# Four matmuls over the identity ahead of TensorE's first work, and the router's bias split moved earlier

**Profile.** The page is one execution under the profiler, slowest core; times in us unless marked ns, Lnnn a source line. Parts: engine busy times, 40 slices in busy tenths (PEclk is TensorE's granted clock), DMA queues, the critical chain, the costliest instruction groups (busy, mean ns, idle before and its releaser), DMA issues.

```text
span 309.3 us, 7379 instructions
## 1 busy us (share of the span) xinstructions
PE 294.7 (95%) x2164; PEld 258.4 (84%) x2165; DVE 206.2 (67%) x768; ACT 176.9 (57%) x331; POOL 159.4 (52%) x184
## 2 busy tenths in 40 slices
PE   1999989999999999999999999999999999999996
PEld 1566767778779776888889999999999999988885
DVE  4656789776757768495854666666666666546876
ACT  2697478747855364733234777777777777433230
POOL 6200306657646575747640177777777777760000
PEclk9999999999999999999999999999999999999999
DMA  7922125101111110101332233333333331008972
GB/s 195 334 74 73 35 70 172 55 9 52 38 43 33 39 45 26 63 19 54 114 119 55 54 103 103 99 100 104 113 89 93 102 98 61 29 3 229 293 226 69
DMA packets 32086, 28.48 MB, mean 92 GB/s; under 512 B 3991, under 2 KB 28704, under 8 KB 32064
## 3 DMA queue, kind: packets, MB, share of 16 engines
q1 hardware_dynamic: 27520, 19.73, 23.1%
q0 software_dynamic: 4544, 8.47, 8.2%
HBM read 15.63 MB, written 13.47 MB: 94 GB/s over the span
## 4 chain that ended last, share of the span: by engine, by line
PE 87%; DVE 6%; ACT 3%; DMA 2%; POOL 1%; issue 1%; SPq 0%; DVEq 0%
PE ps L1128 11%; PE ps L915 11%; PE ps L917 11%; PE ps L916 11%; PE ps L1064 9%; PE ps L979 9%; PE ps L952 7%; PE ps L966 5%; PE ps L1107 3%; PE ps L1000 3%; PE ps L934 2%; ACT prob L427 2%; PE ps L938 2%; DMA smalls<-small 2%; DVE nmax L608 1%; PE ps L930 1%
## 5 line engine op out<-in xcount | busy, mean ns | idle before, releaser
L390 POOL DMA_INDIRECT ybuf<-yrow,yid x78 | 77.1, 989 | 41.3 <-DVE yrow L844 21.3
L369 POOL DMA_INDIRECT xbuf<-xrow,pos x64 | 63.4, 990 | 21.0 <-issue 18.0
L834 DVE TENSOR_TENSOR ehid<-esil,ps 128x512 f32<-128x512 f32 x39 | 26.8, 687 | 33.8 <-ACT esil L536 33.7
L915 PE MATMUL ps<-gT_hi,w_slot 128*128 128x256 f32 x156 | 47.2, 303 | 0.1
L501 ACT ACTIVATE sil<-ps 128x512 f32<-128x512 f32 x32 | 19.1, 598 | 47.0 <-PE ps L917 46.9
L917 PE MATMUL ps<-gT_hi,w_slot 128*128 128x256 f32 x156 | 43.9, 282 | 0.0
L916 PE MATMUL ps<-gT_lo,w_slot 128*128 128x256 f32 x156 | 43.9, 281 | 0.0
L1128 PE MATMUL ps<-w_dn,ehid 128*128 x312 | 41.3, 275 | 0.2 <-issue 0.2
L547 ACT ACTIVATE w_slot<-w_parts 128x1024 fp32r x39 | 41.0, 1052 | 0.4 <-issue 0.4
L536 ACT ACTIVATE esil<-ps 128x512 f32<-128x512 f32 x39 | 23.3, 597 | 28.5 <-PE ps L917 27.2
L1128 PEld LDWEIGHTS ps<-w_dn,ehid 128*128 128x128 f32 x312 | 38.3, 192 | 0.5 <-issue 0.4
(11 more groups left out here) (140 smaller groups left out, 574.0 us busy)
## 6 DMA issues: line engine op xcount, KB each, us to landing
xg<-xbuf SPq DMA_DIRECT2D x39, 130.0 KB
raw<-wall SPq DMA_DIRECT2D x10, 256.0 KB, 2.8
xrow<-ybuf SPq DMA_DIRECT2D x8, 256.0 KB, 5.4
xbuf<-padrow SPq DMA_DIRECT2D x15, 130.0 KB, 2.9
out<-x_all SPq DMA_DIRECT2D x7, 256.0 KB, 4.2
x_all<-x SPq DMA_DIRECT2D x3, 512.0 KB, 7.2
w_dn<-wall SPq DMA_DIRECT2D x1, 1280.0 KB, 8.3
ybuf<-yrow,yid POOLq DMA_INDIRECT x78, 2.3
```

The source lines that it names most:

```text
L369: pl.indirect_dma_start(out=xbuf, out_offset=bass.IndirectOffsetOnAxis(ap=pos[:, g, n:n + 1], axis=0), in_=xrow[k][b % 2][:, tile, :], in_ ...
L390: pl.indirect_dma_start(out=ybuf, out_offset=bass.IndirectOffsetOnAxis(ap=yid[q][:, k:k + 1], axis=0), in_=yrow[q][:, k, :], in_offset=Non ...
L915: pe.matmul(dst, a_lo, b_hi, start=True, stop=False)
```

**Old kernel.**

| what | value |
|---|---|
| time, median of 3 runs (lowest to highest) | 311.74 us (311.44 to 312.01) |
| the profiled execution, own time | 311.09 us |
| its span in the trace | 309.3 us |
| TensorE matmul busy | 294.7 us, 95% |
| VectorE busy | 206.2 us, 67% |
| ScalarE busy | 176.9 us, 57% |
| GpSimd busy | 159.4 us, 52% |
| chain that ended last | TensorE 87%, VectorE 6%, ScalarE 3%, DMA 2%, GpSimd 1%, issue 1% |
| granted TensorE clock, 0 to 4 us and 4 to 8 us | 1.00 and 1.00 of full speed |

**Reference program.**

```python
def layer(x):                                   # x: 4 x 1024 x 128
    h = layernorm(x)
    K, Q, V = h @ Wk.T, h @ Wq.T, h @ Wv.T
    s = where(causal, Q @ K.T / sqrt(128), -inf)
    x = x + softmax(s) @ V

    h = layernorm(x).reshape(4096, 128)
    shared = sum(ffn(h, sw1[i], sw2[i], sw3[i]) for i in range(2))
    logits = h @ router_w.T + expert_bias        # 8 experts
    rw, sel = top_k(logits, 2)
    combine = einsum(softmax(rw), one_hot(sel, 8))
    return x + (sum(combine[:, e:e+1] * ffn(h, w1[e], w2[e], w3[e]) for e in range(8)) + shared)

def ffn(x, w1, w2, w3):                          # hidden size 256
    return silu(x @ w1.T) * (x @ w3.T) @ w2.T
```

**Patch.** TensorE, ahead of everything else, waits for the identity (which GpSimd makes) and multiplies the identity with four copies of itself side by side, 512 columns, four times into PSUM bank 3; nothing reads the result. VectorE's `bias_split` (five dependent operations on 1x32 values) moves from behind the seventh query tile to before the first row maximum.

```diff
@@ VectorE, ahead of the loop over query tiles
             ve.wait_ge(S["const"], 1)
             own.link(ve.tensor_copy(count[:, 0, :], region0[:]))
+            bias_split()
             row_max(0)
             after(ve, "pow1", 2)
             shift_1(1)
@@ VectorE, in the loop over query tiles
                     if k == 6:
                         shift_1(b + 2)
-                if n == 6:
-                    bias_split()
                 if 2 <= n <= NX + 1:
                     weight_rest(n - 2)
@@ TensorE, its first work
+            pe.wait_ge(S["ident"], 1)
+            for _ in range(4):
+                pe.matmul(bank(3), ident[:], ident[:].unsqueeze(1).broadcast_to([P, 4, P]), start=True, stop=True)
             pe.wait_ge(s_small, 16)
             pe.matmul(bank(6, C), wq_t, wk_t, start=True, stop=True).then_inc(S["mm"], 1)
-            pe.wait_ge(S["ident"], 1)
             fill(0, 0)
             fill(0, 1)
             after(pe, "mt", 0)
```

**Forecast.** TensorE was taken to bound the kernel, with the chain hanging on something else as well in two places. 311.74 - 0.6 - 0.92 = 310.2 us, taken as 310.3 for small losses, between 309.7 and 311.3.

**Outcome.** Faster: a run takes 0.68% less time than it did.

| kernel | median | lowest to highest | runs |
|---|---|---|---|
| before | 311.88 us | 311.44 to 312.38 | 6 |
| after | 309.75 us | 309.64 to 309.89 | 6 |

The ratio is 0.9932, with a 95% interval of 0.9919 to 0.9944: 2.1 us less (1.7 to 2.5). The two profiled runs lie closer together: 311.09 us with a span of 309.3 before, 309.75 us with a span of 308.0 after. That is a difference of 1.3 us, and the 0.8 us between the two numbers is the question of this study.

The account below looks back on a forecast made before the run.

Parts of the forecast that it names:

- The bias split: On the chain from 37.26 to 38.18 us, ahead of a row maximum and exponential TensorE awaits; moving it saves 0.92 us.
- The split costs nothing in its new place: Before the first row maximum it takes 0.73 us of VectorE idle time; nearly all of both gains should stay.
- The passes: At TensorE's start: last transpose ends near 9.1 us instead of 9.39, four products 0.34 us sooner; some 0.6 us in all.
- The way to slower: Passes at 1062 ns an instruction end near 10 us, first products 2.1 us late: 312.9 us; slower by over 0.2%: 0.05.
- The lead stays: After the bias split's old place the chain is mostly TensorE's, which keeps a lead; no size given.

**Why the prediction was right, and where it was short.**

The kernel became faster by 2.1 us in one comparison and by 1.8 in a second one, because two things left the path: the bias split, worth 0.91 us in the profiles, and TensorE's products at half pace at the start, worth 0.9 us on the average of the profiles. The forecast was 310.3 us, between 309.7 and 311.3; the measured 309.75 lies at its low end.

**The bias split, reckoned at 0.92 us: right.** VectorE made its five operations right ahead of the row maximum for which the eighth tile's exponential, and behind it TensorE, waited. In the three profiles with the split in its old place it is 23.09 to 23.10 us from the second tile's exponential to the eighth's, in the five with it moved 22.18 to 22.19: 0.91 us, in every profile. With the split moved alone the median fell by 0.67 us (interval 0.3 to 1.1), which holds the 0.91.

**The split costs nothing in its new place: right.** The first row maximum moved from 12.10 to 12.45 us, but the second exponential still came 0.50 us earlier (16.45 to 15.95), and the chain of waits reaches it through TensorE and ScalarE, with no row maximum on the way.

**The passes, reckoned at 0.6 us: the mechanism right, the size too small.** The reckoning was that the four passes over the identity use up TensorE's slow start, so that the last transpose ends 0.3 us sooner and the products behind it take 0.34 us less. TensorE starts at half pace: 512-column instructions 0.85 us apart, then 0.43. The passes move that stretch into the time when TensorE waited for the first loads: with them the pace rose somewhere from 5.1 to 7.5 us in three profiles, and the first product instruction took 667 to 677 ns; in the five profiles without them it still took 944 to 1193 ns at 9.1 to 9.5 us. So the rise does not come at a fixed time of the execution; it came sooner where TensorE had worked on 512-column matmuls since 1.55 us. Against the profile that the forecast was read from, 0.6 us was about right: the second exponential came 0.50 and 0.64 us sooner in the two profiles of after (transposes ending 0.07 and 0.29 us sooner, products 0.35 us shorter in both). But the length of the slow stretch was taken from that one profile of before, where the four product instructions behind the transposes cost 2.16 us. That profile was a favourable one: its run took 311.09 us, and of 41 timed runs of before only 2 were faster. A second profile of the same program had those products at half pace throughout, 3.34 us for the four, and the second exponential at 17.36 instead of 16.45 us. Over the five profiles without the passes that exponential starts at 16.95 us on average (16.45 to 17.58), over the three with them at 16.05 (15.81 to 16.38): 0.9 us, and the passes alone made the median 0.98 us faster (interval 0.6 to 1.4). The term was mis-sized by about 0.3 to 0.4 us; 0.91 and 0.9 add up to 1.8 us. (With the split already moved, the passes brought 1.4 us by the medians, 311.18 to 309.78; whether the excess over 0.98 is more than scatter is not shown.) The sum had also put together two runs that do not match: it took 0.6 us, read from a run of 311.09 us, from a median of 311.74.

The Trainium skill, "TensorE: Matmul & The Clock Gate", Part 1, says that the throttled state is the default which activity releases, and that one kernel shows a different number of slow matmuls from run to run. The traces agree with both: the pace rose only after TensorE had begun to work, by 7.5 us with the passes and not before 9.1 us without them; and one of the four product instructions took 1062 ns in one profile of before, all four 991 to 1062 in another. Why the end of the slow stretch moves, no run here shows.

**The way to slower, passes that end near 10 us and a kernel at 312.9: did not come, and was reckoned wrongly.** It took an instruction's duration, 1062 ns, for the distance between the starts of two; matmuls overlap, and the distance was 0.85 us. In the profile where the passes were slow nearly to the end, the first real product came at 8.08 us instead of 6.57, and the second exponential was still no later than in before's favourable profile (16.38 against 16.45 us).

**Two other causes were tried.** That TensorE's first instructions cost something whatever their size: with one matmul of a single column in place of the passes, the transposes stayed at 462 ns instead of 327 and the time at 310.78 us. That the small weights often land late: in the second profile of before, whose second exponential came 0.91 us later, they landed 0.31 us earlier than in the first. One thing stays open: with the split moved, no passes, and the transposes put ahead of the product of the small weights, the median was 310.58 us, 0.60 us below the split alone; what that order gained, its one profile does not show.

**The lead stays.** From the eighth exponential to the last addition the eight profiles have 266.49 to 266.90 us, on average 266.76 with the split moved and 266.60 with it in its old place: of the 0.91 us at most some 0.2 us was given back later, less than the profiles of one kind differ among themselves.

**What to carry to other kernels.**

Where an engine starts slowly and waits for its first data, work in that wait whose result nothing reads can take the slow stretch off the path, and also the part of the spread that comes with it. Its cost is reckoned from the distance between its instructions (0.85 us at the slow pace here), not from their duration (1062 ns). In two of the three profiles with the passes they outlasted the wait for the small weights and stood on the chain themselves; whether fewer passes would gain more, no run shows. A time read from one profile is one draw: look at where the profiled run lies among the timed ones before a term of the sum is taken from its start. Small dependent operations on an engine with a low busy share are worth moving when the chain of waits runs through them: five of them on 32 values cost 0.9 us here, all of it on the path.

**What the runs showed of the hardware that was not expected.**

- The same program's opening differs by 0.91 us between two profiles, mainly by the end of TensorE's slow stretch: its four product instructions took 2.16 us in one and 3.34 in the other. That opening accounts for nearly all of the difference between the profiled runs: a run's own time less the start of its second exponential is 294.53 to 294.78 us in the three profiles with the split in its old place and 293.80 to 294.03 in the five with it moved.
- Without the passes the timed runs spread over 1.8 us (before, 26 runs; 0.9 and 1.0 in its sets of 6 and 9), 1.1 (split alone, 11), 1.9 (one short matmul, 12) and 0.7 (transposes first, 5); with them over 0.5 (passes alone, 8), 0.25 and 0.5 (after, 6 and 5). More runs spread wider, but the sets of like size say the same. The 0.2% by which the runs of one kernel were taken to differ was too little for before: 1.8 us is 0.6%.
- The granted clock reads 1.00 in the stretches in which the pace is half; only the distances and durations show it. The Trainium skill, "TensorE: Matmul & The Clock Gate", Part 1, warns in its caveats that the recorded clock events of trn2 are unreliable, and these traces agree: 1.00 from 1.5 to 5.1 us, where the passes are 0.85 us apart, and 1.00 behind it, where they are 0.43 apart.
